# Causal mask of the row maxima: from TensorE's mask products to VectorE's maximum instruction

**Trace summary.** One profiled execution on the slowest core, in us unless ns is written; L12 is line 12 of the kernel. 1 busy time (PEld: TensorE's weight loads), 2 busy tenths in 40 slices (PEclk: granted clock), 3 DMA queues, 4 the chain that ended last, 5 costly groups with the idle time before them and its releaser, 6 DMA issues.

```text
span 245.6 us, 5822 instructions
## 1 busy us (share of the span) xinstructions
PE 225.1 (92%) x2321; PEld 148.7 (61%) x2321; DVE 169.3 (69%) x271; ACT 137.7 (56%) x268; POOL 108.8 (44%) x90
## 2 busy tenths in 40 slices
PE   6989988899978989999999999999999899899982
PEld 2478855566555555755865656558766565585552
DVE  7478969921899974667996759759965695941224
ACT  2413723368824364688625986694077548758940
POOL 7635998925632420033181170672570025199000
PEclk9999999999999997999999999999999999999997
DMA  6994500554052000002567000025036000001102
GB/s 183 357 354 145 140 1 1 181 202 142 0 170 89 8 0 3 5 3 98 167 208 220 8 0 5 3 80 179 8 127 213 5 8 3 1 8 43 45 3 85
DMA packets 15792, 21.49 MB, mean 88 GB/s; under 512 B 2069, under 2 KB 9237, under 8 KB 15765
## 3 DMA queue, kind: packets, MB, share of 16 engines
q1 hardware_dynamic: 14704, 19.54, 24.1%
q10 hardware_dynamic: 868, 1.05, 1.4%
q0 software_dynamic: 192, 0.52, 1.0%
HBM read 6.16 MB, written 2.10 MB: 34 GB/s over the span
## 4 chain that ended last, share of the span: by engine, by line
PE 71%; DVE 19%; issue 5%; ACT 2%; POOL 1%; DVEq 0%; POOLq 0%
PE o_ps L463 15%; DVE rowmax L766 10%; PE ring_ps L574 10%; PE ring_ps L529 9%; PE ring_ps L546 8%; PE ring_ps L510 8%; PE ring_ps L481 5%; PE ring_ps L473 5%; PE ring_ps L490 3%; PE ring_ps L520 3%; PE ring_ps L614 3%; DVE rowmax L770 2%; PE ring_ps L560 1%; PE ring_ps L619 1%; DVE xnT L674 1%
## 5 line engine op out<-in xcount | busy, mean ns | idle before, releaser
L878 ACT ACTIVATE probs<-ring_ps 128x512 f32<-128x512 f32 x160 | 84.0, 616 | 24.5 <-PE ring_ps L481 18.7
L766 DVE TENSOR_REDUCE rowmax<-ring_ps 128x2 f32<-128x1024 f32 (+3 forms) x79 | 79.9, 1042 | 23.1 <-PE ring_ps L481 22.3
L546 PE MATMUL ring_ps<-stack_k,stack_q 62*128 62x512 f32 (+3 forms) x320 | 48.4, 373 | 7.1 <-DVE rowmax L766 4.6
L481 PE MATMUL ring_ps<-ident_bf,masks 64*128 64x64 bf16 (+1 forms) x704 | 46.5, 209 | 0.0
L574 PE MATMUL ring_ps<-stack_q,stack_k 64*128 64x128 f32 (+3 forms) x256 | 38.8, 366 | 2.7 <-DVE rowmax L766 1.6
L463 PE MATMUL o_ps<-probs,vaug 128*17 128x256 f32 (+3 forms) x496 | 36.6, 435 | 0.4 <-ACT probs L878 0.4
L546 PEld LDWEIGHTS ring_ps<-stack_k,stack_q 62*128 62x128 f32 x320 | 26.1, 189 | 16.8 <-issue 9.0
L481 PEld LDWEIGHTS ring_ps<-ident_bf,masks 64*128 64x128 bf16 x704 | 21.3, 96 | 16.4 <-issue 7.6
L574 PEld LDWEIGHTS ring_ps<-stack_q,stack_k 64*128 64x128 f32 x256 | 21.0, 188 | 10.7 <-issue 8.4
L510 PE MATMUL ring_ps<-xnT,wqk_sb 128*128 128x512 f32 x96 | 24.7, 403 | 2.2 <-DVE wqk_sb L722 1.1
L463 PEld LDWEIGHTS o_ps<-probs,vaug 128*17 128x17 f32 x496 | 12.9, 98 | 21.5 <-issue 16.2
(11 more groups left out here) (91 smaller groups left out, 268.5 us busy)
## 6 DMA issues: line engine op xcount, KB each, us to landing
stack_q<-parts SPq DMA_DIRECT2D x48, 128.0 KB, 2.6
stack_k<-parts SPq DMA_DIRECT2D x42, 128.0 KB, 2.6
probs<-factors SPq DMA_DIRECT2D x2, 1024.0 KB, 9.8
out<-result SPq DMA_DIRECT2D x8, 256.0 KB, 2.6
xbuf<-x SPq DMA_DIRECT2D x3, 512.0 KB, 8.2
xbuf<-x SPq DMA_DIRECT2D x2, 256.0 KB, 3.3
probs<-wqk ACTq DMA_DIRECT2D x2, 256.0 KB, 6.4
stack_k<-parts POOLq DMA_DIRECT2D x4, 128.0 KB, 3.9
```

What stands on the lines that cost most here:

```text
L481: return pe.matmul(diagonal[:, :, half * ROWS:(half + 1) * ROWS], masks[rows, of_maxima, half, :], own, start=False, stop=(half == 1))
L546: pe.matmul(ps[:, s * width:(s + 1) * width], qk[b % 2][0][rows, h // SIDES, tile * P:(tile + 1) * P], qk[b % 2][1][rows, h // SIDES, 0:wi ...
L766: dve.tensor_reduce(of_both, keys, AX_X, ALU.max).then_inc(taken[kind], 2)
L878: act.activation(probs[:, chunk % PROB_SLOTS, :], ps[:, :], ACT.Exp, scale=float(HD) ** -0.5).then_inc(taken[kind], 1)
```

**Old kernel.**

| what | value |
|---|---|
| time, median of 2 runs | 249.16 us (247.86 to 250.46) |
| profiled execution, own time / span | 247.37 us / 245.6 us |
| TensorE busy | 225.1 us, 92% |
| VectorE busy | 169.3 us, 69% |
| ScalarE busy | 137.7 us, 56% |
| GpSimd busy | 108.8 us, 44% |
| mean granted TensorE clock | 0.987 |
| chain of waits, by engine | PE 71%, DVE 19%, issue 5%, ACT 2%, POOL 1% |
| chain of waits, line of the paired row maxima (L766) | 10% |
| mask products of both passes (L481) | 704 products, 46.5 us busy |

**Task.**

```python
xn = _layernorm(x)                               # x: (4, 512, 256)
q, k, v = heads of xn @ Wqkv.T + bqkv            # 16 heads of 16
q, k = _rope(q), _rope(k)
att = einsum('bhqd,bhkd->bhqk', q, k) / sqrt(16)
att = where(tril, att, -inf)                     # causal
s = (softmax(att) @ v) @ Wo.T + bo
g = silu(einsum('btd,rde->bte', xn, factors) / sqrt(8) + bias)
out = x + s * g
```

**Modification.** No chunk of the maxima pass gets a mask product; the last score product closes the bank. VectorE instead runs one instruction per head and query tile, which adds a row of mask to the bank's scores, writes the sum back into the bank, and gives the maximum of the row. The mask is one bf16 tile of 128x512, zero but for its last 128 columns, built on GpSimd behind the masks that are there already; the last `width` columns serve a tile of that width. The scores pass keeps its mask products.

```diff
+LEAST = -3e38
+def masked_by_vector(tile):
+    return True
...
+        causal = sb("causal", [P, T], BF16)
...
-                                pe.matmul(ps[:, s * width:(s + 1) * width],
+                                mm = pe.matmul(ps[:, s * width:(s + 1) * width],
...
-                                          stop=(s == count_heads - 1 and turn < REPEAT[b] - 1))
-                    for half in range(SIDES):
+                                               stop=(s == count_heads - 1 and
+                                                     (turn < REPEAT[b] - 1 or masked_by_vector(tile))))
+                    for half in range(0 if masked_by_vector(both[0][1]) else SIDES):
...
-                    if place_one < BANKS - 1:
+                    if masked_by_vector(tile):
+                        if b == 0 and i == 0:
+                            dve.wait_ge(s_causal, 1)
+                        for n, column in enumerate((first, second)):
+                            for s in range(many):
+                                keys = ring_bank((kind, b, i + n))[:, s * width:(s + 1) * width]
+                                reduced = dve.tensor_tensor_reduce(
+                                    out=keys, in0=keys, in1=causal[:, T - width:], scale=1.0, scalar=LEAST, op0=ALU.add,
+                                    op1=ALU.max, accum_out=found[:, column + s:column + s + 1])
+                            reduced.then_inc(taken[kind], 1)
+                    elif place_one < BANKS - 1:
...
+            after(pool.memset(causal[:], 0.0))
+            pool.affine_select(out=causal[:, T - P:], in_=causal[:, T - P:], compare_op=ALU.is_ge, fill=MASKED, base=0,
+                               pattern=[[-1, P]], channel_multiplier=1).then_inc(s_causal, 1)
```

More of the change, by code:

```diff
@@ L313, in block_kernel @@
         s_masks = sem("masks_built")
+        s_causal = sem("causal_rows_built")
         s_pool_own = sem("pool_own")
@@ L545, in _ @@
                                 rows = slice(side(h).start, side(h).start + DOT_ROWS)
-                                pe.matmul(ps[:, s * width:(s + 1) * width],
-                                          qk[b % 2][0][rows, h // SIDES, tile * P:(tile + 1) * P],
-                                          qk[b % 2][1][rows, h // SIDES, 0:width], start=(s == 0),
-                                          stop=(s == count_heads - 1 and turn < REPEAT[b] - 1))
-                    for half in range(SIDES):
+                                mm = pe.matmul(ps[:, s * width:(s + 1) * width],
+                                               qk[b % 2][0][rows, h // SIDES, tile * P:(tile + 1) * P],
+                                               qk[b % 2][1][rows, h // SIDES, 0:width], start=(s == 0),
+                                               stop=(s == count_heads - 1 and
+                                                     (turn < REPEAT[b] - 1 or masked_by_vector(tile))))
+                    for half in range(0 if masked_by_vector(both[0][1]) else SIDES):
                         for ps, tile, heads in both:
```

**Forecast.** The prediction took TensorE to bound most of the span, VectorE taking over where the maxima crowd. It summed 249.2 - 7 (mask products removed) + 13 (VectorE's added work) to about 255 us, with 247 to 267 us in 8 cases of 10.

**Effect.** The edit cost 4.0% of the run time.

With the change the kernel takes 257.71 us (median of 11 runs, 256.06 to 258.85) against 249.0 us before (median of 10 runs, 245.57 to 250.6): 1.040 times as long, 95% interval 1.035 to 1.044. The ratio, here and in the experiments, is that of the means without executions more than 1.5% above the fastest of their kernel (four of the ten of the kernel before); these means are 257.4 and 247.6 us, so the change costs 9.8 us. The profiled execution took 257.65 us, its span is 255.8 us.

A forecast was written before the change was run, and what follows sets the result against it.

The forecast's parts named there:

- the gain from fewer products: TensorE's stream: removing four mask products behind every pair of maxima chunks, 96 times, gives back 7 us.
- the loss on VectorE: Row maxima on the chain: about 5 us in the crowded stretch plus 7 to 8 us in other bursts.
- the prediction's main term: VectorE's row maxima: longer work there puts 12 to 13 us on the chain.
- How much VectorE would gain: VectorE's maxima: 256 instructions make 126 us against 98.5, some 25 us more after overlap; busy 169 to about 195 us.
- the prediction's slope: Two-input operations from a bank: 0.69 us for 512 columns, 0.425 for 256; by it 0.56 for 384, 0.29 for 128.
- the crowded stretch from 60 to 90 us: Where maxima crowd, VectorE busy 27.4 of 30 us: nothing hides its added work, about 5 us lost.
- the other bursts: Maxima outside 60 to 90 us: ring banks held longer delay scores and the next stage, 7 to 8 us lost.
- a quadruple of products: Four mask products behind a pair of maxima chunks: hold TensorE's stream about 0.1 us, some 10 us in all.
- The remark that an accumulating instruction might be dearer: VectorE's new instruction: if dearer than a plain two-input one, it would add to the 255 us; no size given.

**Why the prediction was right.**

It forecast 255 us, 247 to 267, slower by over 2% as the likeliest; 257.7 us was measured. The direction, the range and the main mechanism held. One step failed, the gain from fewer products, and the loss on VectorE was put somewhat too high. The two errors worked against each other, so that the median came within 3 us is in part luck: against its starting point of 249.2 us the prediction had 6 us of loss, 2.3%, where 9.8 us and 4.0% were measured.

**The main cause, VectorE's longer work in the bursts of maxima.** This was the prediction's main term and it is shown. The change adds 19.9 us of VectorE (169.3 to 189.2) and the kernel loses 9.8 us. That length alone does most of it is shown by a kernel without the new instruction: with the mask products left on TensorE, one plain reduction per head and tile and 128 small reductions of 16 columns thrown in, VectorE was busy 186.6 us, the profile had the clock of the kernel before (0.987), and the kernel took 2.8% longer. Over eight kernels the time rises with VectorE's busy time, with no exception beyond the intervals: 7.9 us more cost almost nothing (0.2%), 11.4 us cost 2.1%, 19.9 us cost 4.0%. So some 8 us found room, and of the next 12 us about 9 show. The total is not the whole story: with the change in the narrow query tiles alone (256 and 128 keys) 11.4 us cost 2.1%, and in the wide ones alone (512 and 384) 8.8 us cost 0.7%.

**How much VectorE would gain.** The prediction priced each instruction by the duration of a two-input operation (0.69 us at 512 columns), counted 126 us, and took off a little for overlap: about 195 us in all. Measured were 189. Durations are the wrong measure, because successive instructions overlap here: the new one starts every 0.65 us at 512 columns while it lasts 0.72. From start to start the maxima take 115 us. Of the 19.9 us, 7.9 come from cutting 113 reductions of one or two banks into 256, which was run alone (177.2 us of VectorE, 0.2% of time). The other 12 are the new instruction itself: 0.65 us against 0.60 for a plain reduction of 512 columns, 0.51 against 0.46 at 384, 0.38 against 0.33 at 256, 0.25 against 0.20 at 128, so 0.05 us on each of 256 instructions. The extra is the same at all four widths, so it does not sit in the columns. That the second input and the write-back are free per column was implied by the prediction's slope, and it holds: 1.04 ns a column, and 0.12 us fixed. The Trainium skill has both a plain reduction and a two-input sum at the 1x mode when an operand lies in a bank (VectorE: DVE Perf Modes, "The perf-mode tier table"), and built-in operations at 1.0417 ns a column plus some 75 ns for each instruction (Vector Engine (DVE) Microarchitecture Reference, "Measured stream behaviour on trn2"). The slope agrees. The fixed part agrees roughly for plain reductions: 0.60 us less 512 columns at that slope leaves 0.07 us, and the small ones of 16 columns start every 0.08 us where the Trainium skill's two figures give an estimate of 0.09. For the new instruction it does not: 0.12 us was measured.

**How much of it would show.** Forecast were 5 us in the crowded stretch from 60 to 90 us and 7 to 8 in the other bursts. The delay of the attention copies grows by 3.2 us from 62 to 87 us, by 2.4 from 115 to 135, and by 2.4 from 185 to 206; it is 10 us at the end, against a forecast of 12 to 13 before the 7 us given back. That is too much by about as much as the gain on VectorE was overrated, 26 us against 20. Some of these 10 us may be TensorE's clock. The kernel with plain reductions and 128 small ones lost 2.8 us in the first of these stretches and only 1.1 and 0.8 us in the other two, which it ran at full clock; the changed kernel lost 2.4 us in each of the two, at a granted clock of 0.92 and 0.93. As it also had 2.6 us more of VectorE in all, the two are not told apart.

**What the mask products' removal gives back.** This is the step that failed. The prediction credited 7 us, from a quadruple of products holding TensorE's stream for 0.1 us, 96 times. Taken away alone, with VectorE's reductions as before, they gave 247.23 us against 247.59, at most some 1.3 us by the interval; put back into the changed kernel they cost nothing that can be measured, 1.043 against 1.040 of the kernel before. Two things can have eaten the gain. In the bursts TensorE waits for VectorE anyway. And TensorE's clock was lower without the products: the mean granted clock was 0.965 against 0.993 with the reductions as before, and 0.960 against 0.973 with the new instruction. Between 75 and 84 us the kernel without the products ran the equal of 7 us at 1.2 GHz, where the kernel before had 2.4 throughout. The prediction did not look at the clock at all. The Trainium skill says that "the default state is throttled, and activity releases the throttle" (TensorE: Matmul & The Clock Gate, "What's actually happening"); the trace agrees, as in the kernel before too the clock fell to 0.50 from 93 to 96 us, behind 3 us in which TensorE was busy for 1.72. But the products did not by themselves keep the clock up: the kernel with one plain reduction per head and all products in place had the same 0.77 from 75 to 90 us as the one without them, where the kernel before had 1.00. How the lost gain splits between the two was not isolated: in a single profile of each, the kernel without the products is about 2 us faster than the kernel before from 115 to 206 us, at full clock, and loses that and a little more in stretches where its clock is partly at half.

**The remark that an accumulating instruction might be dearer.** It was right in kind against a plain reduction; that the instruction is dearer than a plain two-input one is not shown. The call becomes two instructions, but the second adds little, as it runs beside the next one; whatever it, the write-back and the second input add is the 0.05 us above, and which of them it is was not told apart.

So the forecast of 255 us came from 12 to 13 us lost and 7 given back, where the kernel lost 10 and got back nothing that can be measured.

**What to carry to other kernels.**

To move work from the busiest engine to the second, look at the stretches and not at the totals: VectorE had 76 us of idle time and could take only some 8 of them for nothing; its work comes in bursts in which TensorE already waits for it. Price instructions from start to start in a burst. Before a product taken away is credited as a gain, ask whether its engine waits right behind it, and look at the engine's clock with and without it.

**What the runs showed of the hardware.**

- An add with a running maximum over 512 columns of a bank, with the sum written back, starts every 0.65 us; a plain maximum over the same columns every 0.60 us. A second input in bf16 and a write-back do not change the slope of 1.04 ns a column.
- The read of the accumulator, 0.14 us long, starts with the next instruction and runs beside it.
- TensorE's granted clock was lower without the mask products of the maxima: 0.965 against 0.993 in the median of the runs with the reductions as before, and 0.960 against 0.973 with the new instruction. The products alone did not hold it: with all of them in place and one plain reduction per head it was 0.77 from 75 to 90 us, as without them.
